# Three of eight tiles of y turned by VectorE and a DRAM buffer instead of by TensorE

## The edit

`norm` of tiles 3, 6 and 7 is no longer transposed by TensorE. VectorE transposes each 32x32 block of it in one instruction, within the 32 partitions it stands in. Four DMA writes (one for each group of 32 partitions, in pieces of 1 KB) put the blocks into a DRAM buffer where they lie by columns, and one DMA read brings them back with each column in its own partition, 4 KB a partition. ScalarE and VectorE then make `n_hi` and `n_lo` from SBUF instead of PSUM. The writes and the read stand in SyncE's queue behind the loads and in order with the stores. Three of the weight checks move to the stretch before the second attention, and the eighth moves ahead of `n_lo` of tile 7.

```diff
+    BLOCK = 32
+    GROUPS = P // BLOCK
+    BY_BLOCKS = (3, 6, 7)
...
+    turned = nc.dram_tensor("turned", [len(BY_BLOCKS), GROUPS, BLOCK, GROUPS, KT * BLOCK], fp32, kind="Internal").ap()
...
+        columns_first = sb("columns_first", [P, D], fp32)
+
         def yT_banks(t):
-            return att_bank if t in (TPB + 1, TPB + 3) else yT_bank
+            return att_bank if t == TPB + 1 else yT_bank
+
+        def blocks(t):
+            return rowsT[:, :] if t < TPB else ctx_raw[:, t - TPB, :]
+
+        def columns(t):
+            return columns_first[:, :] if t < TPB else ctx_raw[:, t - TPB - 2, :]
+
+        def by_k(rows, t):
+            return rows[:, t % SLOTS, :, :].rearrange("p k (g i) -> p k g i", g=GROUPS)
+
+        def columns_by_k(t):
+            return columns(t).rearrange("p (g k i) -> p k g i", g=GROUPS, k=KT)
 
...
+            def turn_blocks(t):
+                n = BY_BLOCKS.index(t)
+                sp.wait_ge(blocks_ready, n + 1)
+                for g in range(GROUPS):
+                    rows = blocks(t)[g * BLOCK:(g + 1) * BLOCK, :].rearrange("j (a f) -> j a f", a=GROUPS)
+                    sp.dma_start(turned[n, :, :, g, :].rearrange("a j f -> j a f"), rows).then_inc(turned_out[n], 16)
+
+            def load_columns(t):
+                n = BY_BLOCKS.index(t)
+                sp.wait_ge(turned_out[n], 16 * GROUPS)
+                sp.dma_start(columns(t), turned[n].rearrange("a j g f -> (a j) (g f)")).then_inc(columns_in[n], 16)
+
+            turn_blocks(3)
+            load_columns(3)
+            for t in range(TPB):
+                store(t)
+            turn_blocks(6)
+            load_columns(6)
+            turn_blocks(7)
+            load_columns(7)
+            for t in range(TPB, NT - 1):
                 store(t)
...
-                if t > 1:
-                    act.wait_ge(yT_ready, NH * (t - 1))
+                if t - 2 in BY_BLOCKS:
+                    act.wait_ge(blocks_ready, BY_BLOCKS.index(t - 2) + 1)
+                elif t > 1:
+                    act.wait_ge(yT_ready, yT_count(t - 2))
...
+                elif t in BY_BLOCKS:
+                    act.wait_ge(columns_in[BY_BLOCKS.index(t)], 16)
+                    nc.scalar.copy(by_k(n_hi, t), columns_by_k(t)).then_inc(hi_ready, 1)
                 else:
-                    act.wait_ge(yT_ready, NH * (t + 1))
...
+            def transpose_blocks(t):
+                dve.wait_ge(norm_ready, norm_count(t))
+                nc.vector.transpose(blocks(t).rearrange("p (a k i) -> p a k i", a=GROUPS, k=KT),
+                                    norm[:, t % 2, :].rearrange("p (k a j) -> p a k j", a=GROUPS, k=KT)).then_inc(blocks_ready, 1)
...
+                elif t in BY_BLOCKS:
+                    dve.wait_ge(hi_ready, t + 2)
+                    nc.vector.tensor_tensor(by_k(n_lo, t), columns_by_k(t), by_k(n_hi, t), ALU.subtract).then_inc(lo_ready, 1)
...
@@ -592,14 +651,19 @@
             y_statistics(3)
             keep_low(1)
             add_ffn(0)
+            transpose_blocks(3)
             x_statistics(4)
             x_statistics(5)
             keep_low(2)
             x_statistics(6)
             add_ffn(1)
             x_statistics(7)
+            check_zeros()
+            check_w(0)
             keep_low(3)
+            check_w(1)
             add_ffn(2)
+            check_w(2)
             keep_xT(6)
             keep_xT(7)
             add_ffn(3)
@@ -612,20 +676,18 @@
             keep_low(4)
             add_attention(7)
             y_statistics(7)
-            check_zeros()
-            check_w(0)
+            transpose_blocks(6)
             keep_low(5)
-            check_w(1)
+            transpose_blocks(7)
+            check_w(3)
             add_ffn(4)
-            check_w(2)
-            check_w(3)
+            check_w(4)
+            check_w(5)
             keep_low(6)
-            check_w(4)
+            check_w(6)
             add_ffn(5)
-            check_w(5)
-            check_w(6)
+            check_w(7)
             keep_low(7)
-            check_w(7)
             add_ffn(6)
...
-            ffn(2, lambda: transpose_behind(3))
+            ffn(2)
...
-            ffn(5, lambda: transpose_behind(6))
+            ffn(5)
             pe.wait_ge(out_ready, 5)
-            ffn(6, lambda: transpose_behind(7))
+            ffn(6)
```

More of the change, by code:

```diff
@@ L53, in ctx_q_count, with yT_count @@
         return POOL_CENTRED0.index(k) + 1 if b == 0 else len(POOL_CENTRED0) + k + 1
+    def yT_count(t):
+        return NH * (t + 1 - sum(n < t for n in BY_BLOCKS))
     def norm_count(t):
@@ L178, in gated_quant_matmul_ffn_kernel @@
         hi_ready, lo_ready, y_bias_ready = sem("hi_ready"), sem("lo_ready"), sem("y_bias_ready")
+        blocks_ready = sem("blocks_ready")
+        turned_out = [sem(f"turned_out{t}") for t in BY_BLOCKS]
+        columns_in = [sem(f"columns_in{t}") for t in BY_BLOCKS]
         ffn_done, out_ready = sem("ffn_done"), sem("out_ready")
@@ L238, in store @@
                 sp.dma_start(out_rows[t], y[:, t, :]).then_inc(out_written, 16)
-            for t in range(NT - 1):
+            def turn_blocks(t):
[17 more added lines that the diff above has]
+            for t in range(TPB, NT - 1):
                 store(t)
@@ L411, in keep_high @@
                         nc.scalar.copy(k_half(n_hi[:, t % SLOTS], h), yT_banks(t)[:, half(h)]).then_inc(hi_ready, 1)
+                elif t in BY_BLOCKS:
+                    act.wait_ge(columns_in[BY_BLOCKS.index(t)], 16)
+                    nc.scalar.copy(by_k(n_hi, t), columns_by_k(t)).then_inc(hi_ready, 1)
                 else:
-                    act.wait_ge(yT_ready, NH * (t + 1))
+                    act.wait_ge(yT_ready, yT_count(t))
                     nc.scalar.copy(n_hi[:, t % SLOTS, :, :].rearrange("p k m -> p (k m)"), yT_banks(t)[:, :]).then_inc(hi_ready, 1)
```

## What the kernel has to compute

```python
def fake_quant(x, s, z):
    q = jnp.clip(jnp.round(x / s + z), 0.0, 255.0)
    return (q - z) * s

# attention: a product of two tensors quantised to whole numbers of 0 to 255
x = x + jnp.tanh(g_xattn[0]) * jnp.matmul(fake_quant(layernorm(x), s1, z1), fake_quant(ctx, s2, z2))
# FFN: rows of x (called y in the kernel) normalised again, times the scaled weight
w_deq = weight * weight_scale
x = x + jnp.tanh(g_ffn[0]) * (jnp.einsum('bsi,oi->bso', layernorm(x), w_deq) + bias)
```

## Baseline

| | us |
|---|---|
| median of 3 runs | 113.55 (112.8 to 114.53) |
| the profiled execution: time, span of its profile | 112.8, 111.0 |
| busy in the span: TensorE, VectorE, ScalarE, GpSimd | 104.2 (94%), 80.0, 53.2, 56.0 |
| one check of a weight slice on VectorE (x8): mean, shortest | 1.852, 1.21 |
| one bias add of 128x1024 on GpSimd (x8): mean | 2.715 |
| one `n_lo` of 128x1024 from PSUM on VectorE: mean | 1.220 |
| one `n_hi` of 128x1024 from PSUM on ScalarE: mean | 1.008 |
| one store of 512 KB: issue to landing, median | 2.6 |
| one load of 512 KB of the context: issue to landing, median | 14.3 |

### Profiler output for the unedited kernel

The page is one execution under the profiler, slowest core; times in us unless marked ns, Lnnn a source line. Parts: engine busy times, 40 slices in busy tenths (PEclk is TensorE's granted clock), DMA queues, the critical chain, the costliest instruction groups (busy, mean ns, idle before and its releaser), DMA issues.

```text
span 111.0 us, 1752 instructions
## 1 busy us (share of the span) xinstructions
PE 104.2 (94%) x658; PEld 58.2 (52%) x658; DVE 80.0 (72%) x132; ACT 53.2 (48%) x50; POOL 56.0 (50%) x69
## 2 busy tenths in 40 slices
PE   2999989979899999999999999999999999999980
PEld 2998854334446446446455444454464554643660
DVE  0666688378898897993508039889999999999230
ACT  4007898877894674999987000336361030030000
POOL 3235728232592208979999960222079999100000
PEclk9999999999999999999999999999999999999999
DMA  2799999999999999600404044000000310040441
GB/s 85 259 314 422 422 407 410 404 412 412 407 412 409 401 416 398 255 3 3 177 12 195 0 189 189 0 0 3 0 0 6 130 59 0 0 189 0 189 148 50
DMA packets 6489, 21.62 MB, mean 195 GB/s; under 512 B 848, under 2 KB 1104, under 8 KB 6480
## 3 DMA queue, kind: packets, MB, share of 16 engines
q1 hardware_dynamic: 6336, 21.50, 49.1%
q10 hardware_dynamic: 144, 0.00, 0.1%
HBM read 17.31 MB, written 4.19 MB: 194 GB/s over the span
## 4 chain that ended last, share of the span: by engine, by line
PE 72%; DMA 12%; SPq 6%; DVE 3%; ACT 2%; issue 2%; POOL 1%; DVEq 0%
PE spare_bank L733 25%; PE ffn_bank L733 19%; DMA ctx_raw<-ctx_kv 12%; PE yT_bank L707 5%; PE ffn_bank L778 5%; PE att_bank L716 4%; SPq L212 4%; PE ffn_bank L716 3%; PE yT_bank L716 3%; PE spare_bank L716 3%; PE yT_bank L778 2%; PE att_bank L707 2%; SPq L204 1%; DVE y L504 1%; ACT ctx_u L383 1%
## 5 line engine op out<-in xcount | busy, mean ns | idle before, releaser
L316 POOL TENSOR_TENSOR y<-y,bias_g 128x1024 f32<-128x1024 f32 x8 | 21.6, 2715 | 0.0
L383 ACT ACTIVATE ctx_u<-ctx_raw,par,inv 128x1024 uint8<-128x1024 f32 x15 | 18.3, 1232 | 1.6 <-DMA ctx_raw<-ctx_kv 1.6
L404 ACT ACTIVATE norm<-y,y_beta,y_alpha 128x1024 f32<-128x1024 f32 (+1 forms) x9 | 10.2, 1144 | 15.6 <-POOL y_beta L295 15.6
L303 POOL TENSOR_SCALAR ctx_q<-ctx_u,nzero 128x1024 bf16<-128x1024 uint8 x12 | 13.4, 1116 | 4.9 <-ACT ctx_u L383 3.1
L561 DVE SCALAR_TENSOR_TENSOR w_differs<-w,w_raw 128x1024 uint8<-128x1024 f16 x8 | 14.7, 1852 | 0.0
L733 PE MATMUL spare_bank<-w,n_hi 128*128 128x512 f16 x64 | 14.6, 379 | 0.0
L733 PE MATMUL spare_bank<-w,n_lo 128*128 128x512 f16 x64 | 14.6, 379 | 0.0
L292 POOL TENSOR_TENSOR y_alpha<-y_var,neg_half 128x1 f32<-128x1 f32 x8 | 4.4, 548 | 19.7 <-DVE y_var L508 19.7
L465 DVE BATCH_NORM_STATS2 x_stats<-y 128x6 f32<-128x512 f32 x16 | 10.3, 682 | 4.8 <-DMA y<-x 4.8
L716 PE MATMUL att_bank<-ctx_q,aT 128*128 128x512 bf16 x48 | 12.2, 380 | 0.9 <-DVE ctx_q L498 0.7
L514 DVE BATCH_NORM_STATS2 y_stats<-y 128x6 f32<-128x512 f32 x16 | 10.3, 684 | 1.0
(11 more groups left out here) (79 smaller groups left out, 151.2 us busy)
## 6 DMA issues: line engine op xcount, KB each, us to landing
ctx_raw<-ctx_kv SPq DMA_DIRECT2D x16, 512.0 KB, 14.3
w_raw<-w_t SPq DMA_DIRECT2D x8, 512.0 KB, 15.8
y<-x SPq DMA_DIRECT2D x7, 512.0 KB, 15.8
out<-y SPq DMA_DIRECT2D x7, 512.0 KB, 2.6
y<-x SPq DMA_DIRECT2D x2, 256.0 KB, 3.1
bias_g<-bias SPq DMA_DIRECT2D x1, 512.0 KB, 16.7
out<-y SPq DMA_DIRECT2D x1, 256.0 KB, 2.0
out<-y SPq DMA_DIRECT2D x2, 128.0 KB, 2.0
```

The source lines that it names most:

```text
L303: nc.gpsimd.tensor_scalar(ctx_q[:, k, :], ctx_u8[:, k, :], nzero2[:, :], 1.0, ALU.add, ALU.mult).then_inc(ctx_q_pool, 1)
L316: nc.gpsimd.tensor_tensor(y[:, t, :], y[:, t, :], bias_g[:, :], ALU.add).then_inc(y_bias_ready, 1)
L383: nc.scalar.activation(ctx_u8[:, k, :], ctx_raw[:, k, :], ACT.Identity, bias=zero2, scale=inv2[:, :]).then_inc(ctx_u8_ready, 1)
L404: nc.scalar.activation(norm[:, t % 2, cols], y[:, t, cols], ACT.Identity, bias=y_beta[:, t:t + 1], scale=y_alpha[:, t:t + 1]).then_inc(nor ...
```

## Timing with the edit

Slower: a run takes 4.2% more time than it did.

The kernel with the change took 117.88 us (median of 5 runs, 117.52 to 119.52) against 113.55 us before (112.8 to 114.53). The ratio is 1.042, with a 95% interval of 1.034 to 1.051 (the quotient of the two medians, 1.038, lies inside it). This is slower, and it lies above the range that was given.

The account below looks back on a forecast made before the run. The prediction took TensorE to set the time from about 60 us on, with GpSimd on the path and VectorE as full late. Its sum was 113.55 + 1.0 - 0.5 = about 114.0 us, range 111.4 to 117.0.

Parts of the forecast that it names:

- late stretch: FFN of tiles 6 and 7 to the last product: up to 1.74 us saved on TensorE, about 0.5 us of gain expected.
- GpSimd is on the path: Before tile 4's transposes: TensorE waits for VectorE's add of tile 3, which sat idle 4.43 us for GpSimd's bias adds.
- tile 3's 0.87 us of TensorE: Tile 3's eight transposes removed from TensorE: 0.87 us that should not arrive, since TensorE already waits before tile 4's transposes.
- GpSimd's delay: Up to tile 3's add: three moved checks and ScalarE's wait for columns make GpSimd end about 1 us later.
- The length of the trip through DRAM: Block writes and read-back of a tile: twice some 2.6 us by the stores, fitting before ffn of 6 and 7.
- columns of tile 3: Tile 3's read-back from DRAM: ScalarE waits for columns that can only be written once the context loads have drained.
- strongest case named on the slow side: Block transposes run at half speed and tile 3's columns come late: 117 us; slower by over 2% had chance 0.30.

## Looking back

### Why the prediction was wrong

The forecast was 114.0 us with a range of 111.4 to 117.0 us, and no change by over 2% as the likeliest case. The kernel took 117.88 us, against 113.55 us before.

**The main cause of the 4.3 us is that three weight checks moved beside GpSimd's bias adds.** With only the order of the checks changed, and no tile transposed by VectorE, the kernel took 117.45 us against 113.2 us. With the whole change but without those three checks it took 114.48 us against 113.2 us, 1.3 us of loss instead of 4.3. A check is VectorE's comparison of one slice of the fp16 weight with the float32 weight; both lie in SBUF.

The two losses, 4.25 and 1.3 us, add up to more than the whole change cost. The traces name two reasons: with the block transposes in place the second check meets only a small operation of GpSimd (0.49 us instead of 0.97), and the late stretch of the changed kernel, from the FFN product of tile 4 to the last product, gains 0.5 us more than where the three checks are left out (0.91 us against 0.38 us).

**That GpSimd is on the path was right.** The prediction read that TensorE waits ahead of the transposes of tile 4, for VectorE's add of tile 3, which waits for GpSimd's bias adds. That add started 4.67 us later after the change, and TensorE's transposes 4.68 us later. That tile 3's 0.87 us of TensorE would buy nothing was right too: with tile 3 alone by blocks and the checks in their old places the kernel took 114.48 us against 113.2 us.

**The step that failed is the size of GpSimd's delay: "about 1 us" was 4.0 us.** (4.7 us in the profiles, less 0.7 us that was there before VectorE's first new operation.) The prediction named its sources and charged them together as one. Each check, 1.21 us of VectorE alone, took about 1 us from GpSimd: a bias add of 2.36 us became 3.40, a root of 0.56 us became 1.53, two centrings of 2.21 us became 3.17. With three checks moved alone that is 3.0 us. The low half of tile 3, which now reads two operands from SBUF, took 0.97 us more in a kernel where tile 3 alone went by blocks, and the block transpose ahead of the statistics about 0.5 us. These sum to 4.5 us. In the kernel with everything the second check, which now came later, cost 0.49 us instead of 0.97, and it was 4.0. From the first of the slowed bias adds to the last one GpSimd never idles, so none of this is absorbed; of the 1.2 us of the block transpose, which comes earlier, GpSimd's short idle times ahead of that stretch take up more than half.

**The cost comes from the kind of operation.** With statistics of one SBUF operand and the same length put in the places of the three checks, the kernel took 113.25 us against 113.23 us, and the bias adds, roots and centrings of GpSimd were as long as before. Nor does the writing do it: before the change the low half of tile 3, with one of its operands in PSUM, wrote a whole tile to SBUF beside a bias add, and that add took its 2.36 us. The Trainium skill, "SBUF — State Buffer", section "SBUF: two separate sides", says that VectorE with two SBUF inputs and a GpSimd operation that reads SBUF take a shared pair of ports in turn, and the one that comes second waits for the whole of the other. The traces agree: a check started with a bias add took its 1.21 us and the add was 1.04 us longer, and the next check, started while that add ran, took 2.24 us instead of 1.21.

**A term was missing: TensorE's clock.** The prediction had no term for what follows a long wait. After an idle stretch of 3.63 us the granted clock fell to the lower level, 1.2 GHz, and the eight transposes and attention 7 took 6.95 us up to the FFN product of tile 4 instead of 4.35 us, 2.6 us more. This is from an execution 1.3 us longer than the median. With the three checks moved alone the wait was 3.03 us and the loss 1.68 us, at a mean granted clock of 0.985 over the span, which most executions of the changed kernel had too; so the loss in the median one is probably nearer to 1.7 us (no trace of one was taken). With two checks moved the wait was 2.07 us, the clock in the profile stayed at 2.4 GHz behind it, and the kernel took 115.05 us: 1.8 us of loss for two checks, and another 2.4 us for the third.

**The late stretch was nearly right.** The prediction gave tiles 6 and 7 0.5 us of their 1.74 us, because VectorE is as full as TensorE there. In the profile of the changed kernel the stretch from the FFN product of tile 4 to the last product was 0.91 us shorter than before. With these two tiles alone by blocks, and the three checks left out, it was 0.39 us shorter, and the kernel took 113.09 us against 113.2 us, a ratio of 0.995 to 1.001. TensorE waited 1.6 us for VectorE's low halves there, 0.25 us of which it had waited before. Ahead of the last product VectorE had two checks fewer and two block transposes of 1.24 us more than before: like for like. One of the checks that remain is the eighth, which the change moved directly ahead of the low half of tile 7: in the changed kernel it ran from 104.40 to 105.54 us, while the high half was ready at 104.41 us. Behind the low half, where it stood before, it would have let the last product start up to 0.8 us earlier; this is an estimate from these rows, and no run shows it.

**The length of the trip through DRAM was wrong and did not matter much.** It was put at twice 2.6 us, by the stores. It took 9.1 and 8.9 us for tiles 6 and 7: 1.8 us to issue four writes, some 3.4 us until the last had landed, 3.9 us for the read. Still TensorE lost at most 0.3 us to it ahead of the FFN product of tile 6; ahead of the last product it was VectorE that it waited for. The columns of tile 3 came late as predicted, and ScalarE waited 1.27 us for them. What part of the delay that wait has was not measured by itself; the rows of GpSimd show no idle time for ScalarE behind it.

The strongest case named on the slow side (block transposes at half speed, columns of tile 3 late, 117 us) happened by half: the columns of tile 3 came late, but a block transpose took 1.24 us, and with tile 3 alone by blocks the loss was some 1.2 us. That its 117 us lies near the measured time is chance; the time came from the moved checks and the clock.

### What to carry to other kernels

Before work is moved into the idle time of one engine, look at what runs on its neighbour there and whether that neighbour is on the path: VectorE's idle time beside a full GpSimd was free for an operation with one SBUF operand and cost 1 us for each with two. Charge every such operation separately, by the rows in which the same pair already meets, and look whether the sum opens a wait on TensorE that lowers its clock: here two checks cost 1.8 us and the third another 2.4 us. Sparing an engine time also helps only as far as the next fullest one can follow: of 1.74 us spared to TensorE in the late stretch 0.4 to 0.9 us arrived, as it then waited for VectorE.

### What the runs showed of the hardware

- VectorE's transpose of 32x32 blocks over 128x1024 float32 took 1.24 us with the blocks written in a permuted order, about as long as VectorE's add of that size (1.28 us).
- VectorE work with two operands in SBUF held up even a tiny operation of GpSimd on 128x1 operands: 0.56 us became 1.53. In the kernel with the first three checks left out VectorE's own comparison of 128x2 elements took 2.27 us beside a bias add and 0.17 us before.
- In these profiles TensorE's clock was at 2.4 GHz after idle stretches of 2.07, 2.18 and 2.33 us, and below it after 3.03 and 3.63 us: a mean of 0.72 of full speed in the 6.0 us behind the first, and 0.62 in the 6.9 us behind the second, 4 us of them at the lower level, 1.2 GHz. These are single executions, and they give no sharp border: with tile 3 alone by blocks (2.18 us of idling in the profile) three of ten executions had a mean granted clock of 0.985 over the span and took 115.8 to 116.1 us instead of 114.4; no trace of them was taken.
- Four writes of 128 KB in pieces of 1 KB took 0.44 us each to issue, one after the other, so the last of the four was issued 1.3 us after the first.
